# A one-core transformer block: second part's attention and router moved between other tiles, an earlier constants' load, spread embedding products, another order in the last tile

**Trace summary.** The page is one execution under the profiler, slowest core; times in us unless marked ns, Lnnn a source line. Parts: engine busy times, 40 slices in busy tenths (PEclk is TensorE's granted clock), DMA queues, the critical chain, the costliest instruction groups (busy, mean ns, idle before and its releaser), DMA issues. The chain is left out here.

```text
span 153.3 us, 2557 instructions
## 1 busy us (share of the span) xinstructions
PE 142.6 (93%) x936; PEld 126.2 (82%) x936; DVE 91.7 (60%) x241; ACT 61.1 (40%) x141; POOL 35.9 (23%) x54
## 2 busy tenths in 40 slices
PE   6979989999999989999999979889999999999972
PEld 2766876578789989999799968769999999999950
DVE  0045988789766989983677599626132342234552
ACT  3028569933368112495122332347204225134010
POOL 2002510200082632130323300065040514405000
PEclk9999999999999999999999999999999999999999
DMA  5999997000000000000000000000001000000002
GB/s 154 350 394 421 410 416 293 2 0 0 4 0 2 0 4 0 0 0 4 0 0 2 4 0 0 0 2 4 0 0 59 0 0 4 0 0 2 0 0 99
DMA packets 3884, 10.09 MB, mean 66 GB/s; under 512 B 416, under 2 KB 1952, under 8 KB 3872
## 3 DMA queue, kind: packets, MB, share of 16 engines
q1 hardware_dynamic: 3872, 9.93, 17.1%
HBM read 9.32 MB, written 0.61 MB: 65 GB/s over the span
## 5 line engine op out<-in xcount | busy, mean ns | idle before, releaser
L791 DVE TENSOR_TENSOR act_ring<-bank,act_ring 128x222 f32<-128x222 f32 (+1 forms) x32 | 14.8, 463 | 35.8 <-PE bank L985 35.7
L492 ACT ACTIVATE act_ring<-bank 128x222 f32<-128x222 f32 (+1 forms) x32 | 13.4, 417 | 44.1 <-PE bank L985 41.9
L358 POOL TENSOR_TENSOR act_ring<-act_ring,weight 128x222 f32<-128x222 f32 (+1 forms) x15 | 13.2, 883 | 56.8 <-DVE act_ring L791 43.4
L983 PE MATMUL bank<-slot_r_hi,ffn_hi 128*128 128x222 f32 (+1 forms) x64 | 20.5, 320 | 1.2 <-DVE act_ring L791 0.8
L983 PE MATMUL bank<-xT_hi,ffn_hi 128*128 128x222 f32 (+1 forms) x64 | 20.3, 316 | 1.2 <-DVE act_ring L791 0.6
L984 PE MATMUL bank<-xT_lo,ffn_hi 128*128 128x222 f32 (+1 forms) x64 | 19.4, 303 | 0.0
L984 PE MATMUL bank<-slot_r_lo,ffn_hi 128*128 128x222 f32 (+1 forms) x64 | 19.4, 303 | 0.0
L985 PE MATMUL bank<-slot_r_hi,ffn_lo 128*128 128x222 f32 (+1 forms) x64 | 19.4, 303 | 0.0
L985 PE MATMUL bank<-xT_hi,ffn_lo 128*128 128x222 f32 (+1 forms) x64 | 19.3, 302 | 0.0
L983 PE MATMUL bank<-mixr_hi,ffn_hi 128*128 128x222 f32 (+1 forms) x48 | 14.8, 309 | 0.9 <-DVE mixr_lo L802 0.9
L594 DVE TENSOR_TENSOR ffn_lo<-ffn_raw,ffn_hi 128x384 fp32r<-128x384 f32 x24 | 15.2, 671 | 0.0
(11 more groups left out here) (163 smaller groups left out, 308.9 us busy)
## 6 DMA issues: line engine op xcount, KB each, us to landing
ffn_raw<-ffn_w SPq DMA_DIRECT2D x8, 576.0 KB, 12.4
front_sb<-front SPq DMA_DIRECT2D x6, 239.0 KB, 4.4
x_sb<-x SPq DMA_DIRECT2D x1, 555.0 KB, 7.6
valout<-value_w SPq DMA_DIRECT2D x1, 512.0 KB, 5.9
qkw_raw<-qk_w SPq DMA_DIRECT2D x2, 256.0 KB, 6.2
rest<-rest_w SPq DMA_DIRECT2D x1, 392.0 KB, 8.1
x_sb<-x SPq DMA_DIRECT2D x1, 370.0 KB, 6.8
out<-yT SPq DMA_DIRECT2D x2, 185.0 KB, 1.9
```

The source lines that it names most:

```text
L358: nc.gpsimd.tensor_tensor(at, at, weight[h][:, 1, :], ALU.mult).then_inc(act2w, 1)
L492: nc.scalar.activation(act_ring[:, n % 2, slot, 0:TOK[n // FT]], up_bank(n, 0), ACT.Silu).then_inc((silu1, silu2)[slot], 1)
L791: nc.vector.tensor_tensor(at, up_bank(n, 1), at, ALU.mult).then_inc((act1, act2)[slot], 1)
L983: nc.tensor.matmul(dst, w[0], x[0], start=start, stop=False, skip_group_check=open_bank)
```

**Starting point.**

- time, median of 3 runs: 155.26 us (155.0 to 155.37)
- profiled execution: its time: 155.06 us
- profiled execution: its span in the trace: 153.3 us
- TensorE matmul (PE) busy: 142.6 us (93%), 936 matmuls
- VectorE (DVE) busy: 91.7 us (60%), 241 instructions
- ScalarE (ACT) busy: 61.1 us (40%), 141 instructions
- GpSimd (POOL) busy: 35.9 us (23%), 54 instructions
- TensorE clock granted: 9 tenths or more in each of 40 slices, mean 1.00
- DMA in slices 4 to 6 of 40: 421, 410 and 416 GB/s with the slices at 9 tenths or more

**Reference program.**

```python
h = embed(x)                            # patches 16x16 -> 256, class token, positions
h = h + attention(layernorm(h))         # rotary, softmax, per image (37 rows)
h = h + experts(layernorm(h))
# experts(x):
    probs = softmax(x @ gate_w.T)                   # 8 experts
    vals, idx = top_k(probs, 2)
    rw = vals / sum(vals)
    weight = zeros(N, E).at[arange(N)[:, None], idx].add(rw)
    common_w1, common_w3 = x @ w_gate.T, x @ w_up.T # 256 -> 1024
    d1 = einsum('enr,efr->enf', einsum('nd,erd->enr', x, A1), B1) * 2.0
    d3 = einsum('enr,efr->enf', einsum('nd,erd->enr', x, A3), B3) * 2.0
    act = silu(common_w1[None] + d1) * (common_w3[None] + d3)
    out = einsum('ne,enf->nf', weight, act) @ w_down.T
    z = einsum('enf,erf->enr', act, A2)             # rank 16
    out = out + einsum('ne,enr,edr->nd', weight, z, B2) * 2.0
```

**Modification.** Five things change, all in the order of queues. The load of the first constants (320 KB) is issued behind the second piece of the first part's patches and embedding weights, and not behind the fourth. Embedding products of the second part are cut into groups of images and set between the first part's transposes, scores and tiles. In the first part's tiles the second part's scores come after the first slot part of tile 4, its transposed probabilities at the end of tile 4, its weighted values early in tile 5, its transposes in tile 6, and its router, rank products and masks in tile 7; the queues of ScalarE and DVE follow. On DVE, chunks of `tile_lo` for tiles 4 and 7 stand elsewhere, and `tile_lo(6)`, `tile_lo(7)` come later against the attention's steps. In the last tile (15) `slot_part(n, 1, 1)` comes before `first_ranks(13)` and `down(13)`. No instruction's operands change.

```diff
--- before.py
+++ after.py
@@ -301,7 +301,7 @@
             for k in range(KX):
                 at = slice(k * FRONT, (k + 1) * FRONT)
                 sp.dma_start(front_sb[:, at], front[:, at]).then_inc(ld_front[k], 16)
-                if k == 3:
+                if k == 1:
                     sp.dma_start(cst1[:], const1).then_inc(ld_const1, 16)
             sp.dma_start(valout[:], value_w).then_inc(ld_value, 16)
             for s in range(2):
@@ -556,19 +556,22 @@
                 silu(n, 0)
                 if n != FT:
                     mix_hi_part(n - 1)
-                if n == FT - 1:
-                    xT_hi_part("b1")
-                silu(n, 1)
-                act_hi_part(n)
                 if n == 4:
                     exp_scores(1)
                     act.wait_ge(s_warm, 2)
                     nc.scalar.activation(warm[:], zeros[:, 0:1], ACT.Silu).then_inc(s_warm, 1)
+                elif n == FT - 1:
+                    ranks_hi_part(1)
+                silu(n, 1)
+                if n == FT - 1:
+                    mask_copy(1)
+                act_hi_part(n)
+                if n == 4:
                     v_copy(1)
+                elif n == FT - 2:
+                    xT_hi_part("b1")
                 elif n == FT - 1:
                     mix_hi_part(n)
-                    ranks_hi_part(1)
-                    mask_copy(1)
                     gap_to_tanh(1)
                 elif n == FT:
                     weight_copy(1)
@@ -910,11 +913,11 @@
             mix_lo_part(0)
             act_lo_part(1)
             rotate(1, 0)
-            tile_lo(4, (0, 1))
+            tile_lo(4, (0,))
             mix_lo_part(1)
             gated(2, 1)
             act_lo_part(2)
-            tile_lo(4, (2,))
+            tile_lo(4, (1, 2))
             gated(3, 0)
             mix_lo_part(2)
             rotate(1, 1)
@@ -922,39 +925,41 @@
             gated(3, 1)
             act_lo_part(3)
             tile_lo(5, (0, 1))
+            top_scores(1)
             gated(4, 0)
             mix_lo_part(3)
             tile_lo(5, (2,))
-            top_scores(1)
-            tile_lo(6)
             gated(4, 1)
             act_lo_part(4)
-            tile_lo(7)
+            tile_lo(6)
+            copy_probsT(1)
+            inv_sums(1)
+            tile_lo(7, (0, 1))
+            add_attention(1, (0, 1, 2))
             gated(5, 0)
             mix_lo_part(4)
-            copy_probsT(1)
-            inv_sums(1)
+            add_attention(1, (3, 4))
             gated(5, 1)
             act_lo_part(5)
-            add_attention(1, (0, 1, 2))
+            tile_lo(7, (2,))
+            normalise(1)
             gated(6, 0)
             mix_lo_part(5)
-            add_attention(1, (3, 4))
+            act_lo_part(6)
             gated(6, 1)
-            act_lo_part(6)
-            normalise(1)
-            gated(7, 0)
+            xT_lo_part("b1")
             mix_lo_part(6)
-            xT_lo_part("b1")
-            gated(7, 1)
-            act_lo_part(7)
-            mix_lo_part(FT - 1)
             logits_of(1)
             choose(1)
             ranks_lo_part(1)
+            gated(7, 0)
+            slot_inputs(1, 0, (0,))
+            gated(7, 1)
+            slot_inputs(1, 0, (1,))
+            act_lo_part(7)
+            mix_lo_part(FT - 1)
+            slot_inputs(1, 1)
             score_gap(1)
-            slot_inputs(1, 0)
-            slot_inputs(1, 1)
             gated(FT, 0)
             weigh(1)
             gated(FT, 1)
@@ -994,9 +999,10 @@
             def embedding(h, k, groups):
                 if h == 0:
                     pe.wait_ge(ld_front[k], 16)
-                elif k in X1_PIECES and groups[0] == 0:
+                elif k in X1_PIECES:
                     pe.wait_ge(ld_x1[X1_PIECES.index(k)], 16)
-                if h and k == 0:
+                if h and k == 0 and groups[0] < 2:
+
                     pe.wait_ge(resid_ready[0], GROUPS[0])
                     pe.wait_ge(xnorm_ready["a0"], GROUPS[0])
                 for g in groups:
@@ -1028,7 +1034,7 @@
                                                 valout[:, (KD + k) * D:(KD + k + 1) * D], start=k == 0, stop=k == KD - 1)
                 last.then_inc(vo_mm, 1)
 
-            def transpose_rows(s):
+            def transpose_rows(s, groups=None):
                 h = int(s[1])
                 if s == "b0":
                     pe.wait_ge(pT_copied, GROUPS[0])
@@ -1037,7 +1043,7 @@
                     pe.wait_ge(mask_ready, 2)
                 elif s == "b1":
                     pe.wait_ge(pT_copied, through(1))
-                for g in range(GROUPS[h]):
+                for g in groups or range(GROUPS[h]):
                     r = group_rows(h, g)
                     if s == "a1" and g >= 2:
                         pe.wait_ge(xnorm_late, g - 1)
@@ -1046,7 +1052,8 @@
                     for k in range(KD):
                         last = nc.tensor.transpose(xT_bank(s, k)[:, g * GR:g * GR + r],
                                                    xnorm[s][0:r, g, k * P:(k + 1) * P], ident[0:r, 0:r])
-                last.then_inc(xT_mm[s], 1)
+                if groups is None or GROUPS[h] - 1 in groups:
+                    last.then_inc(xT_mm[s], 1)
 
             def queries_keys(h, s):
                 pe.wait_ge(qkw_hi[s], 1)
@@ -1238,20 +1245,25 @@
                 embedding(0, k, range(GROUPS[0]))
             embedding_end(0, range(LATE, KX), range(GROUPS[0]))
             value_out()
-            transpose_rows("a0")
-            embedding(1, 0, everyone)
+            transpose_rows("a0", (0,))
+            embedding(1, 0, (2,))
+            transpose_rows("a0", (1,))
+            embedding(1, 0, (3,))
+            embedding(1, 0, (0, 1))
             queries_keys(0, 0)
             queries_keys(0, 1)
             values(0)
+            embedding(1, 1, (0,))
             score(0)
-            embedding(1, 1, everyone)
+            embedding(1, 1, (1, 2, 3))
             transpose_probs(0)
             embedding(1, 2, (0, 1))
             weighted_values(0)
             embedding(1, 2, (2, 3))
             embedding(1, 3, everyone)
+            embedding(1, 4, (0,))
             transpose_rows("b0")
-            embedding(1, 4, everyone)
+            embedding(1, 4, (1, 2, 3))
             router(0)
             rank_products(0)
             common(0, 0)
@@ -1260,8 +1272,9 @@
             embedding_end(1, (KX - 1,), (0, 1))
             slot_part(0, 0, 0)
             slot_part(0, 0, 1)
+            embedding_end(1, (KX - 1,), (2,))
             slot_part(0, 1, 0)
-            embedding_end(1, (KX - 1,), (2, 3))
+            embedding_end(1, (KX - 1,), (3,))
             slot_part(0, 1, 1)
             common(1, 0)
             slot_part(1, 0, 0)
@@ -1269,6 +1282,7 @@
             common(1, 1)
             slot_part(1, 0, 1)
             slot_part(1, 1, 0)
+            first_ranks(0)
             slot_part(1, 1, 1)
             common(2, 0)
             slot_part(2, 0, 0)
@@ -1277,36 +1291,36 @@
             slot_part(2, 0, 1)
             slot_part(2, 1, 0)
             queries_keys(1, 0)
-            first_ranks(0)
             down(0)
             slot_part(2, 1, 1)
             for n in range(3, FT):
                 common(n, 0)
                 slot_part(n, 0, 0)
+                if n == 4:
+                    score(1)
+                elif n == 5:
+                    weighted_values(1)
+                elif n == FT - 1:
+                    router(1)
+                    rank_products(1)
                 common(n, 1)
                 slot_part(n, 0, 1)
                 if n == 3:
                     queries_keys(1, 1)
-                elif n == 4:
-                    score(1)
-                elif n == 5:
-                    transpose_probs(1)
                 slot_part(n, 1, 0)
+                if n == FT - 1:
+                    spread_masks(1)
                 first_ranks(n - 2)
                 down(n - 2)
-                if n == FT - 1:
+                if n == FT - 2:
                     transpose_rows("b1")
                 slot_part(n, 1, 1)
                 if n == 4:
                     values(1)
-                elif n == 5:
-                    weighted_values(1)
+                    transpose_probs(1)
             first_ranks(FT - 2)
             down(FT - 2)
-            router(1)
-            rank_products(1)
             common(FT, 0)
-            spread_masks(1)
             common(FT, 1)
             first_ranks(FT - 1)
             down(FT - 1)
@@ -1322,10 +1336,13 @@
                 common(n, 1)
                 slot_part(n, 0, 1)
                 slot_part(n, 1, 0)
+                if n == NS - 1:
+                    slot_part(n, 1, 1)
                 if n >= FT + 2:
                     first_ranks(n - 2)
                     down(n - 2)
-                slot_part(n, 1, 1)
+                if n < NS - 1:
+                    slot_part(n, 1, 1)
```

**Outcome.** Run time went down by 1.0%.

The changed kernel took 153.74 us (median of 4 runs, 153.25 to 153.89) where the kernel before took 155.13 us (154.62 to 155.37, 4 runs beside it). The ratio is 0.990, 95% interval 0.987 to 0.992: faster by 1.0%, or 1.4 us. The profiled execution took 153.81 us with a span of 152.0 us.

The account below looks back on a forecast made before the run. TensorE was taken to bound the kernel, busy 142.6 of 153.3 us, with only its waits to change. Gains of 3.4 us less new waits of about 0.7 gave net 2.7, from 155.26 to 152.5 us, range 151.1 to 154.3.

Parts of the forecast that it names:

- Scores and router sooner: Second part's attention and router one stage sooner: 0.9 us gained at the masks, new waits of about 0.7 against it.
- the wait before the masks: Last tile of the first part: the 0.8 us wait for chosen gets filled by products, 0.9 us with refill.
- the new wait behind the rotated keys: Second part's score(1): loses some 1 us of slack behind the rotated keys, named in the strongest way to slower.
- a DVE too busy around 60 to 65 us: DVE, busy 4.87 of 5 us at 60:65, is squeezed with tiles 5 to 7 still to split; new waits about 0.7 us.
- Early constants: Kernel start: first constants land two pieces earlier, removing the 0.9 us table_r_lo wait; later pieces slip 0.8 us; 0.5 us counted.
- the premise that TensorE is at full clock in every slice: Whole kernel: TensorE taken as busy 142.6 of 153.3 us, at full granted clock in every slice.
- Embedding products spread: Embedding products go ahead of the 0.4 us rot wait and two transposes; DVE is busy there, so 0.6 us in all.
- holes of tiles 0 and 1: First part's tiles 0 and 1: small holes go, 0.2 us gained.
- Tile 4's chunk: Tile 3: one of DVE's two tile 4 chunks moves behind gated(2,1), removing the longest act_ring wait, 0.6 us.
- The last tile: Kernel end: mixr_lo wait goes, 1.0 us with refill; 0.4 taken back for waiting on the gate product; net 0.6.
- The rival for "slower": Tiles 4 to 7: each waits 1 us behind rotated keys and the router's chain on DVE, about 156 us; slower 0.07.

**Why the prediction was right in direction and half in size.**

The forecast was 155.26 to 152.5 us, with a range of 151.1 to 154.3; measured were 155.13 to 153.74 us. Direction and range held. Of the 2.7 us forecast, 1.4 came. The change adds no work, and from 6.22 us on TensorE had its full clock in both profiled executions, so the sum was rightly made over the holes in TensorE's queue; nearly each part of it can be held against a run or a stretch.

The main cause of the measured outcome: the change without its move of the second part's scores and router gains about 2.6 us, nearly all of it by closing holes (embedding products spread, one chunk of tile 4's split taken from ahead of a gate product, the last tile's order), and that move, one stage sooner, costs 1.0 to 1.2 us more than it gains. With that move alone undone the kernel took 152.72 us beside 155.32 us for the kernel before, and with it 153.74 us beside 155.13; with the move alone on the kernel before, the stretch from the second part's first queries product to the last group of products grew from 101.2 to 102.2 us.

- **Scores and router sooner: wrong in sign.** The forecast counted 0.9 us for the wait before the masks and took back 0.7 us for DVE, net +0.2. The 0.97 us hole before the masks did go. But three holes of 0.83, 0.42 and 0.83 us came, at the weighted values, the second part's transposes and the router, and the holes of 0.31 and 0.56 us at the second part's first tile became 0.72 and 0.16. The step that failed is the treatment of the move as one hole filled. It is a chain of TensorE, DVE, ScalarE and GpSimd steps whose every return to TensorE lost slack, and the forecast looked for the new wait behind the rotated keys, where there was none.
- **Its mechanism was partly another.** The forecast feared a DVE too busy around 60 to 65 us. DVE fell to 2.13 us busy of 5 there: it stood 2.35 us behind a silu that ScalarE had put behind its exponentials and two table loads of 1.28 us, and then did 2.34 us of weight splitting ahead of the copy of the probabilities. With the split set into the idle time, the 0.83 us hole was gone and the two after it unchanged (0.42 and 0.82 us). So this hole was one of order, not of load. Whether the other two, at the transposes and the router, can be closed was not tried; their releasers are the normalised rows behind GpSimd's inverse root, which starts at 76.14 us behind a mix although its input is there at 74.2, and the low halves of the transposed rows, which end at 80.96 us.
- **Early constants: open, where 0.5 us was forecast.** The wait of 0.86 us for the table made from these constants went, and the first row statistics, which need the whole first embedding, still started at 10.22 us where they had started at 10.23. The step that failed is the premise that TensorE is at full clock in every slice. In the profiled execution before, its first products started 0.43 us apart up to 4.07 us and 0.22 us apart from there; after, the full clock came only at 6.22 us, so the embedding products ahead of the table ended at 9.08 us and not 8.01, with none of them waiting for its load. Over eight profiles the full clock came between 4.07 and 6.93 us. With it by 4.4 us, the statistics started at 9.61 us with the early load and at 10.04 and 10.23 with the late one; with it from 6.2 us on, at 10.22 and 10.45 early and 10.56 late. With the late load put back the kernel took 154.04 us beside 155.32 for the kernel before, which neither shows nor rules out a small gain.
- **Embedding products spread: right, a little undersized.** 0.6 us was forecast, less than the holes of 0.35, 0.35 and 0.42 us that the products stand in front of, because DVE was busy there, and 0.2 more for holes of tiles 0 and 1: 0.8 in all. With the products put back together, the stretch from the first part's first row statistics to the second part's first queries product grew from 36.4 to 36.7 us in five kernels to 37.6, by 0.9 to 1.2 us. From start to start the three holes were 0.46, 0.51 and 0.58 us; two are gone, 0.44 of the third stays, and one of 0.43 us before the first part's router is new. Why the discount for DVE was too large is not shown; that DVE itself waited for TensorE there is the likely reason.
- **Tile 4's chunk: right.** 0.6 us forecast, and the hole of 0.80 us with refill, behind a gate product on DVE, is gone. No run put this chunk back alone; with only the move of scores and router on the kernel before, where the chunk stands as before, the hole stays. In the kernel before this chunk took 1.34 us, with two instructions of GpSimd beside it, where a chunk alone takes 0.55.
- **The last tile: right.** 0.6 us forecast, from 1.0 gained and 0.4 taken back; with the old order put back, the stretch from the second part's first queries product to the last group of products grew from 100.7 to 101.4 us, and the traces show the hole of 1.04 us and the new one of 0.37.
- **The rival for "slower"** had the right place, the second part's chain between tiles 4 and 7, and too high a price: 1 us for each tile, where the sum of new over old holes was 1.1 us.

**What to carry to other kernels.**

A move of a whole chain of stages is priced at each of its returns to the bounding engine, and by what stands in front of each link in the other engines' queues; the wait that it fills is only the first entry. Look for work without a deadline (here a weight split) that stands behind a late wait and ahead of an urgent copy: an idle engine before it and a late one behind it are the sign. A load set forward delays those that it overtakes (the third piece landed at 6.26 to 6.94 us and not at 5.57 to 6.01), and whether that costs depends on whether the consumer is there: it cost 0.1 to 0.4 us where TensorE was at full clock by 5.5 us, and nothing where it was not by 6.2. So look at the spacing of the first products before a wait near the start is priced, and compare stretches that begin behind the moment of the full clock.

**What the runs showed of the hardware.**

At the start TensorE runs at half rate until a moment that differs from one execution to the next: its products start 0.43 us apart up to 4.07 us in one and up to 6.93 us in another, and 0.22 us apart from there, while it had been busy with warm-up products since 1.3 us in both. The spread of 2.9 us is 1.4 us of products, as much as the whole change is worth.

TensorE's granted clock can fall again behind the router's small products. One profile shows it: in the kernel with the embedding products put together (windows of 1 us; the granted clock is the number behind POOL's count):

```profile
80.00:81.00 1.00, 0.85 (x8) 0.67 (x6) 1.00 (x4) 0.53 (x3) 0.46 (x1) 1.00 0.00 0
81.00:82.00 1.00, 0.49 (x6) 0.52 (x6) 0.30 (x1) 0.24 (x1) 0.78 (x2) 1.00 0.00 0
82.00:83.00 1.00, 1.00 (x14) 1.00 (x14) 0.40 (x2) 0.39 (x1) 0.00 (x0) 0.94 0.00 0
83.00:84.00 1.00, 1.00 (x4) 1.00 (x5) 0.93 (x5) 0.00 (x0) 0.00 (x0) 0.50 0.00 0
84.00:85.00 1.00, 1.00 (x5) 1.00 (x4) 0.93 (x3) 0.00 (x0) 0.00 (x0) 0.50 0.00 0
85.00:86.00 1.00, 1.00 (x5) 1.00 (x5) 0.97 (x3) 0.48 (x1) 0.00 (x0) 0.50 0.00 0
86.00:87.00 1.00, 1.00 (x8) 1.00 (x8) 0.39 (x1) 0.32 (x1) 0.00 (x0) 0.85 0.00 0
```

After the hole of 0.83 us and products of 8 and 16 columns the clock stands at 0.50 from 82.88 to 86.29 us, the lower of its two levels (1.2 GHz, where 1.00 is 2.4), and products of 370 columns then start 0.31 us apart and not 0.17. From the router's first product to the first product behind the rank products this execution took 4.97 us, where the changed kernel took 3.43: 1.5 us. Before the change the same router had no hole ahead of it (PE busy 1.00 of 1 us at 85:86), and none of the 33 runs beside the experiments had a mean clock under 0.996, nor had the kernel with only the move undone in its 4. The five experiments with the move in place had 21 of 39 runs at 0.989 or below; the changed kernel itself had 0 of 4, so the change's own measured time holds none of it. Where the clock falls in the runs without a profile is not shown, nor was the hole before the router tried apart from the rest of the move.

The Trainium skill, page "TensorE: Matmul & The Clock Gate", section "Part 1: The HAM clock gate", says that the throttled state is the default and activity releases it, and that the clock has two levels. By that rule a stretch of little activity is a price of its own, beside its holes. The traces agree, with products 0.43 us apart at the start and with 0.50 behind such a stretch.

DVE's split of a weight chunk takes longer while GpSimd works. The kernel after had these beside the three chunks at 65.62 us that took 2.34 us:

```profile
65.55 0.68 POOL L358 TENSOR_TENSOR act_ring<-act_ring,weight 128x222 f32<-128x222 f32 x1 [5.50 <-DVE act_ring L794]
66.36 0.72 POOL L366 TENSOR_TENSOR mix_ring<-act_ring 128x222 f32<-128x222 f32 x1
```

Taken one by one, the three chunks took 1.02, 0.93 and 0.55 us. In the kernel with the split set forward, four chunks at 61.72 took 1.96 us, each of them 0.55, with GpSimd idle until its next instruction:

```profile
65.14 0.68 POOL L358 TENSOR_TENSOR act_ring<-act_ring,weight 128x222 f32<-128x222 f32 x1 [5.49 <-DVE act_ring L794]
```

The Trainium skill, page "SBUF — State Buffer", section "SBUF: two separate sides", says that a DVE instruction with two inputs in SBUF and a GpSimd instruction that reads SBUF exclude each other for the length of one instruction. These rows agree: set forward, the split met no instruction of GpSimd and was shorter.
